# A decoder layer on one core: the first loads split over two queues, one weight copy earlier, and batch 1's norm statistics and x's split reordered

## The diff under test

The three blocks of weight rows for B, C and dt and the six small loads are issued from ScalarE's queue in place of SyncE's. x is loaded in two transfers of 512 KB, one for each batch, each with a semaphore of its own, and TensorE waits for the second only at its third pair of tiles. On ScalarE, the copy of the third turned weight block stands ahead of the exponentials and the logarithm of dt, and these stand behind the convolution's first tap of the next block. In the passage to attention, the sums of squares of batch 1 stand behind output tile 4 in place of tile 6, and the transposes and the split of batch 0's normed x stand ahead of the k projections and their split on all three engines; on VectorE batch 1's norm stands ahead of the split of k as well.

```diff
--- before.py
+++ after.py
@@ -207,7 +207,7 @@
         y_mv = fs[:, 102:108].rearrange("p (j s) -> p j s", j=SETS)
 
         const, gaps = sem("const"), sem("gaps")
-        ld_x, ld_conv, ld_par, ld_w, ld_wv, ld_wo = sem("ld_x"), sem("ld_conv"), sem("ld_par"), [sem(f"ld_w{i}") for i in range(3)], sem("ld_wv"), sem("ld_wo")
+        ld_in, ld_conv, ld_par, ld_w, ld_wv, ld_wo = [sem(f"ld_in{b}") for b in range(B)], sem("ld_conv"), sem("ld_par"), [sem(f"ld_w{i}") for i in range(3)], sem("ld_wv"), sem("ld_wo")
         xt_pe, xt_done = sem("xt_pe"), sem("xt_done")
         wt_pe, wt_done = sem("wt_pe"), sem("wt_done")
         proj_done, z_read = sem("proj_done"), sem("z_read")
@@ -273,17 +273,9 @@
 
         @block.sync
         def _(sp):
-            sp.dma_start(x_in[:], x.rearrange("b (i p) d -> p (b i) d", p=P)).then_inc(ld_x, 16)
-
-            sp.wait_ge(const, 4)
-            for r, at in enumerate((0, 32, 64)):
-                sp.dma_start(w_rows[at:at + NS, 8], w_in[2 * DI + NS * r:2 * DI + NS * (r + 1), :]).then_inc(ld_w[0], 16)
-            sp.dma_start(cw_bc[0:NS], conv_w[DI:DI + NS, 0, :]).then_inc(ld_conv, 16)
-            sp.dma_start(cw_bc[32:32 + NS], conv_w[DI + NS:DI + 2 * NS, 0, :]).then_inc(ld_conv, 16)
-            sp.dma_start(cb_bc[0:NS], conv_b[DI:DI + NS].unsqueeze(1)).then_inc(ld_conv, 16)
-            sp.dma_start(cb_bc[32:32 + NS], conv_b[DI + NS:DI + 2 * NS].unsqueeze(1)).then_inc(ld_conv, 16)
-            sp.dma_start(dtb, dt_bias.unsqueeze(1)).then_inc(ld_conv, 16)
-            sp.dma_start(alog, a_log.unsqueeze(1)).then_inc(ld_conv, 16)
+            for b in range(B):
+                sp.dma_start(x_in[:, BT * b:BT * (b + 1)], x[b].rearrange("(i p) d -> p i d", p=P)).then_inc(ld_in[b], 16)
+
             sp.dma_start(w_rows[:, 4:8], w_in[DI:2 * DI, :].rearrange("(t p) d -> p t d", p=P)).then_inc(ld_w[1], 16)
             sp.dma_start(cw, conv_w[0:DI, 0, :].rearrange("(t p) k -> p t k", p=P)).then_inc(ld_conv, 16)
             sp.dma_start(cb, conv_b[0:DI].rearrange("(t p) -> p t", p=P), allow_slow_non_contiguous=True).then_inc(ld_conv, 16)
@@ -330,7 +322,7 @@
             for t in range(RAWS, MT // 2):
                 ctx_load(t)
             sp.wait_ge(seg_pe, 2 * UNITS)
-            sp.dma_start(x1[:], x.rearrange("b (i p) d -> p (b i) d", p=P)).then_inc(ld_x, 16)
+            sp.dma_start(x1[:], x.rearrange("b (i p) d -> p (b i) d", p=P)).then_inc(ld_in[0], 16)
 
 
             def pair_weights(p):
@@ -468,12 +460,22 @@
                 act.add_instruction(mybir.InstLoadActFuncSet(act_func_set_id=number, name=nc.get_next_instruction_name(),
                                                              engine=mybir.EngineType.Activation))
 
+            act.wait_ge(const, 4)
+            for r, at in enumerate((0, 32, 64)):
+                act.dma_start(w_rows[at:at + NS, 8], w_in[2 * DI + NS * r:2 * DI + NS * (r + 1), :]).then_inc(ld_w[0], 16)
+            act.dma_start(cw_bc[0:NS], conv_w[DI:DI + NS, 0, :]).then_inc(ld_conv, 16)
+            act.dma_start(cw_bc[32:32 + NS], conv_w[DI + NS:DI + 2 * NS, 0, :]).then_inc(ld_conv, 16)
+            act.dma_start(cb_bc[0:NS], conv_b[DI:DI + NS].unsqueeze(1)).then_inc(ld_conv, 16)
+            act.dma_start(cb_bc[32:32 + NS], conv_b[DI + NS:DI + 2 * NS].unsqueeze(1)).then_inc(ld_conv, 16)
+            act.dma_start(dtb, dt_bias.unsqueeze(1)).then_inc(ld_conv, 16)
+            act.dma_start(alog, a_log.unsqueeze(1)).then_inc(ld_conv, 16)
             tables(LN_EXP_SET)
             weights_t(0)
             act.wait_ge(ld_conv, 16 * 8)
 
             for n in range(5):
-                weights_t(n + 1)
+                if n != 1:
+                    weights_t(n + 1)
                 act.wait_ge(proj_done, n + 1)
                 if n >= 2:
                     act.wait_ge(conv_step, 3 * (n - 1))
@@ -485,6 +487,8 @@
 
                     act.activation(dt_raw[64:80].rearrange("p (b l) -> p b l", b=B), banks(0)[64:80], ACT.Relu, bias=dtb)
                     act.activation(dt_neg[64:80].rearrange("p (b l) -> p b l", b=B), banks(0)[64:80], ACT.Abs, bias=dtb).then_inc(dt_read, 1)
+                    weights_t(2)
+                if n == 1:
                     act.wait_ge(dt_read, 1)
                     act.activation(dt_neg[64:80], dt_neg[64:80], ACT.Exp, scale=-1.0).then_inc(dt_exp, 1)
                     act.activation(a_pos, alog, ACT.Exp).then_inc(a_exp, 1)
@@ -561,10 +565,10 @@
                 act.activation(xt_hi[:, :, 2 * P * g:2 * P * (g + 1)], ps[:, X1_BANKS[g]].rearrange("p (k r) -> p k r", k=DK), ACT.Copy).then_inc(xt1_hi, 1)
 
             split(0)
+            for g in range(BT // 2):
+                x1_upper(g)
             for n in range(1, 3):
                 upper(0, 0, n, 7 - n, n - 1)
-            for g in range(BT // 2):
-                x1_upper(g)
             upper(0, 0, 0, 7, 2)
             for g in range(BT // 2, TT // 2):
                 x1_upper(g)
@@ -939,7 +943,7 @@
                 dve.tensor_tensor(w_lo[:, g % 2], w_raw[:], w_hi[:, g % 2].bitcast(F32), ALU.subtract).then_inc(w_done, 1)
 
             mean_squares(0)
-            dve.wait_ge(ld_x, 32)
+            dve.wait_ge(ld_in[0], 32)
             scan_sums(range(BT))
             scan_moments(range(BT))
             scan_variances(0)
@@ -961,11 +965,11 @@
                 dve.tensor_tensor(lo, ps[:, bank], hi.bitcast(F32), ALU.subtract).then_inc(qk_done, 1)
 
 
-            for n in range(1, 3):
-                lower(0, 0, n, 7 - n, n - 1)
             for g in range(BT // 2):
                 x1_rests(g)
             scan_norms(1)
+            for n in range(1, 3):
+                lower(0, 0, n, 7 - n, n - 1)
             lower(0, 0, 0, 7, 2)
 
             dve.wait_ge(m_pe, 1)
@@ -1279,8 +1283,8 @@
         def _(pe):
             pe.sem_inc(qk_pe, 3)
             pe.wait_ge(const, 9)
-            pe.wait_ge(ld_x, 16)
             for g in range(TT // 2):
+                pe.wait_ge(ld_in[g // DK], 16)
                 if g >= 2:
                     pe.wait_ge(xt_done, g - 1)
                 for i in range(2):
@@ -1463,10 +1467,10 @@
             out_tile(3)
             pe.wait_ge(y_read, CT * UNITS)
             out_tile(4)
+            square_sums(1)
             out_tile(5)
             pe.wait_ge(st_done, NCH - 1)
             out_tile(6)
-            square_sums(1)
             out_tile(7)
 
             PARTS = ((0, 0), (0, 1), (1, 0))
@@ -1504,10 +1508,10 @@
 
             pe.wait_ge(m_step, 1)
             pe.transpose(ps[:, 0, 0:MT], m_f[:], ident[0:MT, 0:MT]).then_inc(m_pe, 1)
+            for g in range(BT // 2):
+                x1_transposed(g)
             for n in range(1, 3):
                 project(0, 0, 0, n, 7 - n, True)
-            for g in range(BT // 2):
-                x1_transposed(g)
             pe.wait_ge(xt1_lo, BT // 2)
             project(0, 0, 0, 0, 7, True)
             pe.wait_ge(qk_done, 3)
```

## What the kernel has to compute

```python
# block 1 (attn): projection, causal conv of 4 taps, chunked scan
zxbcdt = u @ W_in.T
z, xBC, dt = zxbcdt[..., :512], zxbcdt[..., 512:1056], softplus(zxbcdt[..., -16:] + dt_bias)
xBC = silu(conv(xBC) + conv_b)                 # x (512), B (16), C (16)
y  = ssd_chunk_scan(x, dt, -exp(A_log), B, C, D)
yg = y * silu(z)
yn = yg * rsqrt(mean(yg * yg) + EPS) * norm_w
x  = layernorm(x + yn @ W_out.T)
# block 2 (xattn)
q = x @ Wq;  k, v = split(context @ Wkv)       # 16 heads of 64
x = layernorm(x + softmax(clip(mask(q @ k.T / 8), -5, 5)) @ v @ Wo + bo)
# block 3 (ffn): two quantized linear layers with a gelu between, layernorm
```

## Where the time went without the edit

| what | value |
|---|---|
| time, median of 3 runs | 569.0 us (565.93 to 569.27) |
| the profiled execution's own time | 568.5 us |
| its span | 566.8 us |
| TensorE busy | 517.2 us, 91% of the span |
| VectorE busy | 454.8 us, 80% |
| ScalarE busy | 356.5 us, 63% |
| GpSimd busy | 58.0 us, 10% |
| mean granted TensorE clock | 0.965 of full speed |
| the chain that ended last | PE 77%, DVE 11%, ACT 6%, issue 3%, DMA 1%, POOL 1% |

### Profiler output for the unedited kernel

How to read it: one execution, slowest core, us unless ns; L and a number is a source line. 1 busy time by engine, 2 the same in 40 slices (tenths; PEclk the granted TensorE clock), 3 DMA queues, 4 the chain that set the end, 5 groups by cost and what they waited for, 6 DMA issues and landing times.

```text
span 566.8 us, 7642 instructions
## 1 busy us (share of the span) xinstructions
PE 517.2 (91%) x2951; PEld 290.7 (51%) x2951; DVE 454.8 (80%) x599; ACT 356.5 (63%) x444; POOL 58.0 (10%) x63
## 2 busy tenths in 40 slices
PE   5797898999978999999999999999999999996444
PEld 3344676777855444454454454564554454454223
DVE  4597377967566789988998898946999999968986
ACT  1667675675017565666666667527877978738864
POOL 4000032534420000000000000000001000002211
PEclk9899799999989999999999999999999999999777
DMA  5405410002300000000000000105000000000001
GB/s 153 148 15 102 84 38 20 20 1 76 95 19 21 17 20 19 1 19 20 11 9 20 20 1 20 65 1 167 1 19 20 1 0 1 2 0 0 20 19 37
DMA packets 25508, 18.71 MB, mean 33 GB/s; under 512 B 3968, under 2 KB 24368, under 8 KB 25472
## 3 DMA queue, kind: packets, MB, share of 16 engines
q1 hardware_dynamic: 25472, 18.23, 11.6%
HBM read 16.58 MB, written 1.25 MB: 31 GB/s over the span
## 4 chain that ended last, share of the span: by engine, by line
PE 77%; DVE 11%; ACT 6%; issue 3%; DMA 1%; POOL 1%; POOLq 0%; ACTq 0%; DVEq 0%
PE ps L1544 20%; PE ps L1532 16%; PE ps L1493 13%; PE ps L1359 8%; PE ps L1577 4%; PE ps L1553 2%; PE ps L1443 2%; PE ps L1315 2%; PE ps L1403 1%; PE ps L1373 1%; DVE fs L1166 1%; DVE xc L788 1%; PE ps L1412 1%; DMA x_in<-in_x_dram 1%; PE ps L1420 1%
## 5 line engine op out<-in xcount | busy, mean ns | idle before, releaser
L580 ACT ACTIVATE e_buf<-ps,m_bias 128x1024 f32<-128x1024 f32 x128 | 135.7, 1112 | 67.3 <-PE ps L1532 67.2
L1544 PE MATMUL ps<-e_buf,v_all 128*64 128x512 f32 x512 | 123.7, 604 | 0.0
L978 DVE TENSOR_SCALAR e_buf<-e_buf 128x2048 f32<-128x2048 f32 x64 | 78.2, 1222 | 29.7 <-ACT e_buf L580 29.7
L989 DVE TENSOR_TENSOR e_sum<-e_sum,e_buf 128x2048 f32<-128x2048 f32 x31 | 70.8, 2284 | 0.0
L1544 PEld LDWEIGHTS ps<-e_buf,v_all 128*64 128x64 f32 x512 | 31.3, 136 | 60.3 <-issue 60.3
L1532 PE MATMUL ps<-q_hi,k_hi 64*128 64x512 f32 x256 | 57.9, 448 | 0.8 <-ACT e_buf L580 0.7
L1532 PE MATMUL ps<-q_hi,k_lo 64*128 64x512 f32 x256 | 50.7, 392 | 0.0
L1532 PE MATMUL ps<-q_lo,k_hi 64*128 64x512 f32 x256 | 50.3, 389 | 0.0
L1532 PEld LDWEIGHTS ps<-q_hi,k_hi 64*128 64x128 f32 x256 | 24.1, 184 | 49.7 <-issue 43.8
L1315 PE MATMUL ps<-x_t,w_t 128*128 128x512 f32 x72 | 34.8, 627 | 4.5 <-ACT w_t L462 4.4
L516 ACT ACTIVATE v_all<-ps 128x512 f32<-128x512 f32 x32 | 19.1, 598 | 29.4 <-PE ps L1359 29.4
(11 more groups left out here) (219 smaller groups left out, 945.2 us busy)
## 6 DMA issues: line engine op xcount, KB each, us to landing
ctx_raw<-in_ctx_dram SPq DMA_DIRECT2D x8, 256.0 KB, 3.2
w_raw<-in_L_xattn_Wq_dram SPq DMA_DIRECT2D x16, 128.0 KB, 2.3
w_raw<-in_L_xattn_Wkv_dram SPq DMA_DIRECT2D x16, 128.0 KB, 2.3
wf_raw<-in_L_ffn_w_dram SPq DMA_DIRECT2D x2, 1024.0 KB, 6.6
x_in<-in_x_dram SPq DMA_DIRECT2D x1, 1024.0 KB, 5.7
w_rows<-in_L_attn_W_in_dram SPq DMA_DIRECT2D x2, 512.0 KB, 4.5
wv_raw<-in_L_xattn_Wkv_dram SPq DMA_DIRECT2D x1, 1024.0 KB, 12.5
cd_late<-ac_dram SPq DMA_DIRECT2D x4, 256.0 KB, 8.3
```

Source lines behind the costliest of these rows:

```text
L580: act.activation(e_buf[:, u % SLOTS, t], ps[:, 2 * t:2 * t + 2], ACT.Exp, bias=m_bias[:, col:col + 1], scale=AD ** -0.5).then_inc(e_done, 1)
L978: dve.tensor_scalar(e, e, E_LO, E_HI, ALU.max, ALU.min).then_inc(clip_done, 1)
L989: dve.tensor_tensor(e_sum[:], e_sum[:], e_buf[:, u % SLOTS], ALU.add).then_inc(sum_done, 1)
L1544: mm = pe.matmul(ps[AD * h:AD * (h + 1), 4 + g % 2], v_all[:, JT * b + jt, p * P + AD * h:p * P + AD * (h + 1)], e_buf[:, u % SLOTS, t, h] ...
```

## Measured

Change in run time: -1.4%.

The kernel took 560.3 us (median of 5 runs, 559.18 to 561.45) against 569.0 us before (median of 5, 565.93 to 569.27). The ratio is 0.9862, with a 95% interval of 0.9838 to 0.9885: 1.4% faster. The profiled execution took 560.6 us (568.5 before), with a span of 558.9 us (566.8 before). The work is the same: TensorE 517.5 us busy (517.2 before), VectorE 454.5 (454.8), ScalarE 356.4 (356.5), and the mean granted clock 0.962 (0.965). So over the whole span the gain is time in which TensorE no longer stands still. The equal totals hide opposite moves, though: from the kernel before to the kernel after, TensorE's busy time fell by 1.66 us in the head and by 2.54 in the passage to attention, and rose by 4.36 in the tail, where its granted clock was 0.65 and not 0.77. One run of the kernel before, measured beside the experiments, took 1259.23 us and is left out of every ratio.

What follows compares the result with a forecast made beforehand. The prediction took TensorE to bound the scan and the attention steps, with gains only in the head and the passage. Savings of 3.5 + 4.0 = 7.5 us off 569.0 gave 561.5 us, range 557.5 to 565.5.

Steps and rivals of the forecast that it cites:

- The passage was forecast at 4.0 us: Passage to attention: square sums and x's split come earlier, q projection near 163.5 instead of 166.85 us, first scores 4 us sooner.
- k's late split would be done before q's was due: Passage: the k split, moved behind x's split and batch 1's norm, still ends before the q split is due.
- output tile 7 would hold VectorE's last sums: Passage: VectorE's norms, sums and moments end about 2.2 us sooner, held at the last by output tile 7.
- The head was forecast at 3.5 us: Start of the kernel: earlier loads, 1.3 us, and the earlier weight copy, about 2.2 us, together save 3.5 us.
- The copy of the third weight block ahead of the exponentials: Head: VectorE's first x convolution starts about 2.2 us sooner; dt's sums come after it and find the logarithm done.
- The loads were put at 1.3 us: Head: x's first half lands near 5.3 us, transposes partly hidden, weight rows issued about 4 us sooner; 1.3 us expected.
- The named risk: Small weight rows land near 11 us and the late k split holds the first scores; kernel ends slower, about 570 us.
- All that follows should shift by the gain: After head and passage: what is won there shifts all that follows, since TensorE bounds the scan and the attention steps.
- The two terms: The forecast savings in the head, 3.5 us, and in the passage to attention, 4.0 us.

## Looking back

### Why the prediction was right, and where its sizes were off

The main cause of the measured gain (569.0 to 560.3 us) is time taken out of two stretches where TensorE waited for others, and, in the second, the granted clock of 0.50 that followed its longest wait, of 3.69 us: 5.37 us in the passage from the scan to attention (from the first product with `w_out` to the first exponential, 31.72 to 26.35 us), and 4.27 us in the head (up to the first transpose of context tiles, 53.81 to 49.54 us). The prediction named both stretches, counted no clock, and gave 561.5 us.

**The passage was forecast at 4.0 us and measured at 5.37 us.** This was the term that was mis-sized most. The forecast counted only waits: the square sums moved up, and the split of x into an upper and a lower part, which the q projection needs, no longer behind that of k. It had the q projection start 3.35 us sooner and the first scores 4.0, and gave no reason for the 0.65 us between the two. Measured within the passage, the q projection started 3.90 us sooner; behind that start 1.85 us were won by the clock and 0.38 lost to the late k split, which makes 5.37. Each part counts when it is alone: with only the square sums sooner the passage took 27.93 us instead of 31.72, and with only the order of the splits changed 29.14. What was left out is TensorE's clock. In the kernel before TensorE waited 3.69 us for x's split, and the q projection behind the wait ran with its matmuls 0.43 us apart at a granted clock of 0.50 (166.85 to 169.58 us); after the change it came with no wait and its matmuls 0.24 us apart at 1.00 (159.28 to 163.88 us). With 15 useless matmuls put into that wait of the old kernel, and nothing else changed, the q projection started at the same point of the passage, the passage shrank from 31.72 to 29.87 us, and the granted clock from the transposes to the first exponential rose from 0.65 to 1.00. So 1.85 us of the old passage were clock. The first matmul of that projection was 0.80 us long, and that of the k projections in the same trace, at a granted clock of 1.00, 0.50: this had shown it before the change, but the line was quoted as a start time and not read as a rate.

**The forecast that k's late split would be done before q's was due missed.** The k split ended at 161.6 us; the q half that it delayed was ready at 161.47, and TensorE waited 0.86 us for the k split ahead of its last transposes. The wait is in the measured 26.35 us: from the start of the q projection to the first exponential it is 4.60 us after the change and 4.22 in the old kernel with the 15 matmuls, both at a granted clock of 1.00, so the late split cost about 0.4 us. No run had everything but this order, so the figure is a difference of two traces and not a test. It was also said that output tile 7 would hold VectorE's last sums, so that its moments would end 2.2 us sooner; the tile was done at 155.51 us and the sums began at 155.94, behind VectorE's own moments, which ended 2.80 us sooner within the passage.

**The head was forecast at 3.5 us and measured at 4.27 us.** The copy of the third weight block ahead of the exponentials was sized right: 2.2 us forecast, and 2.08 us with the copy moved alone (51.73 against 53.81 us to the scan). The later exponential and logarithm cost nothing, since VectorE needs them only behind the convolution: with the copy moved alone the logarithm was done at 24.42 us and the sum of dt's parts began at 26.24. The loads were put at 1.3 us, with the first half of x landing near 5.3 us. It landed 3.4 us after its issue (3.6 and 3.7 in two other kernels that split x), and the transposes started at 4.35 us; with the loads changed alone the scan began 1.88 us sooner. The 4.5 us that the estimate was taken from was the landing time of transfers with others in flight before them, while the first half of x had none; that this is why it landed sooner was not tested. The loads and the copy alone make 3.96 us, and the 0.31 us to 4.27 are within the 0.39 us by which heads of the same code differ. Most of the loads' gain is the splitting of x: 1.40 us with x in two transfers and everything else left on SyncE, where TensorE then waited 1.57 us for the second block of weight rows.

**The named risk did not come.** The kernel was said to end slower if the small weight rows landed late and the late k split held the first scores. The small weight rows through ScalarE's queue were feared near 11 us; TensorE had them at 8.63 us, after a wait of 0.37 us. Their landing did get slower, a median of 5.4 us against 4.7. Why was not tested. What the second queue saved was waiting for SyncE to issue: the first large block of weight rows was issued at 1.84 us, and at 6.09 us with x in two transfers but all issues left on SyncE.

**All that follows should shift by the gain; only the attention stage did exactly.** It took 344.79 us before and 344.80 after. The scan and the tail (from the first moments of x behind attention to the end), untouched by the change, were 0.60 and 1.13 us longer in the trace after, so 9.64 us won (4.27 and 5.37) gave 7.9 us of span. In eight traces whose scans are the same code that stage took 84.97 to 88.10 us, and the tail 49.02 to 50.22; where the scan took 84.97 us the clock granted to its first 22 us was 1.00, where it took about 86.6 us (four traces) it was 0.92, and where it took 87.39, 87.99 and 88.10 us it was 0.85. The first 22 us of the scan in the same columns as a window view (from and to, length, busy us of five engines, granted clock, DMA), first of the kernel before, then of the kernel with only the order of the splits changed:

```profile
53.81:76.00 22.19, 18.97 (x115) 14.11 (x116) 8.77 (x16) 15.91 (x17) 0.00 (x0) 0.85 0.50 93
```

```profile
53.42:75.60 22.18, 18.69 (x125) 13.78 (x126) 11.10 (x19) 16.17 (x18) 1.33 (x1) 1.00 0.49 92
```

The tail of the kernel after had a granted clock of 0.65 and that of the kernel before 0.77, but in the tail clock and length do not go together: it took 49.02 us at 0.71 and 49.77 at 0.77. No run was made to settle what sets the clock in these two stages in one execution and not in another, so this part is seen and not explained. The loss may also be more than chance: in each of the six kernels with a part of the change or with the 15 matmuls, the whole time fell by less, going by its ratio, than the stage did in the trace, and for the 15 matmuls the 1.85 us lie outside the interval of the whole time, which ends at about 1.6 us. What takes the rest back stays open. The two terms were too small, the losses further down were not foreseen, and the two offset each other: that 561.5 us came so near 560.3 is in part luck.

### What to carry to other kernels

In a kernel that is bound by TensorE on average, look for the stretches where it waits, and on the engine that it waits for, look for instructions that stand ahead of the awaited one and are not needed yet. Moving the awaited one past them was worth about their duration here: passing the k split of 1.28 us alone brought the q projection 1.21 us sooner. Ask as well who waits for what now comes later. Here a TensorE wait of 3.69 us cost more than its length: the matmuls behind it came 0.43 us apart at a granted clock of 0.50, like matmuls at 1.00 came 0.23 us apart, and this took 1.85 us more. So compare the spacing of the matmuls behind a wait, and the granted clock there, with those of like matmuls elsewhere in the trace, and where they differ add what is lost. These 1.85 us were paid once: the two changes that each removed them made 6.37 us alone and 5.37 together. Judge a change of 2 to 4 us by the length of its own stage in the trace between two events that both kernels have, as an untouched stage here moved by up to 3 us between traces, and ask the whole time whether the gain arrives.

### What the runs showed of the hardware that was not expected

- Useless matmuls made a kernel's stage faster: 15 of them in a wait of 3.69 us saved 1.85 us behind it. The whole time did not show it (ratio 0.9988, interval 0.9971 to 1.0005).
- A wait of 3.68 to 3.69 us ahead of the q projection was followed by matmuls 0.43 us apart at a granted clock of 0.50 in all four traces that have it; waits of 1.73, 1.11 and 0.27 us in the same place by matmuls 0.23 to 0.24 us apart at 1.00.
- A wait of nearly the same length was not always followed by a lower granted clock. In the head TensorE waited 3.03 or 3.04 us in six kernels, and the 8 matmuls of the projection behind it took 5.37 to 6.67 us at a granted clock of 0.68 to 0.55 in five of the traces, and in one 3.70 us at 1.00, as behind waits of 0.86 us. In the kernel before, VectorE, which sets the pace there, waited for ScalarE until 24.37 us and was then busy for 8.09 of the 8.27 us up to 32.64, past the end of these matmuls at 27.62 us, so no time hung on it. First the kernel before, then the kernel with only the order of the splits changed:

```profile
22.25 5.37 PE L1315 MATMUL ps<-x_t,w_t 128*128 128x512 f32 x8 [3.03 <-ACT w_t L462]
```

```profile
21.86 3.70 PE L1315 MATMUL ps<-x_t,w_t 128*128 128x512 f32 x8 [3.03 <-ACT w_t L462]
```

- The same code of the scan took 84.97 us in one execution and 88.10 in another, with granted clocks of 1.00 and 0.85 in its first 22 us.
- A first 512 KB transfer with nothing ahead of it landed in 3.4 us; the two blocks of weight rows of the same size, issued 1.0 and 2.7 us behind it with a second 512 KB between, took 7.3 us at the median.
